# Order of requests, evictions and comparisons at the boundaries of a feed-forward stage

## What was changed

The requests of load_xT are issued at the top of unit 7 of a macro and no longer at its end. At the boundaries behind macros 4, 5 and 6 the four evictions come ahead of the first of the operands' rests and no longer behind it. In the first unit of a macro whose set before is a sparse one, the comparison with member 3 and the sums that follow it go behind C21.

```diff
@@ -589,6 +589,8 @@
                         load_down(k)
                 if n in (4, 5):
                     load_res(0, n - 4)
+                if f == BACK_UNIT and macro < MACROS - 1:
+                    load_xT(macro + 1)
                 if macro and f in (4, 6):
                     store_res(macro - 1, f // 2 - 2)
                 if macro and f in (5, 7):
@@ -610,8 +612,6 @@
                         load_half(macro + 1, LOAD_UNITS.index(f))
                     if f in STORE_UNITS:
                         store_turned(macro + 1, STORE_UNITS.index(f))
-                    if f == BACK_UNIT:
-                        load_xT(macro + 1)
 
@@ -1238,10 +1238,16 @@
             def compare(q):
                 need(dve, kept, 4 * q)
                 dve.wait_ge(ab_ok, q + 1)
-                for m in range(1, 4):
-                    first = 1 + m * (m - 1) // 2
-                    dve.tensor_tensor(cmp[:, first:first + m], ab[:, 0:m], ab[:, m:m + 1].broadcast_to([P, m, TOK]),
-                                      ALU.is_ge).then_inc(cmp_ok, 1)
+                for m in (1, 2):
+                    compare_with(m)
+
+            def compare_with(m):
+                first = 1 + m * (m - 1) // 2
+                dve.tensor_tensor(cmp[:, first:first + m], ab[:, 0:m], ab[:, m:m + 1].broadcast_to([P, m, TOK]),
+                                  ALU.is_ge).then_inc(cmp_ok, 1)
+
+            def compare_rest(q):
+                compare_with(3)
                 dve.wait_ge(cmp_ok, 3 * q + 2)
                 dve.tensor_tensor(cmp[:, 0], cmp[:, 1], cmp[:, 2], ALU.add).then_inc(win_ok, 1)
@@ -1270,11 +1276,15 @@
                     q = 2 * (s - 1 - SEL0) + u // 2
                     if u % 2 == 0:
                         compare(q)
+                        if u or place_in_macro(s):
+                            compare_rest(q)
                     else:
                         count_wins(q)
                         zero_losers(q, s - 1, u // 2, (0, 1))
 
             def select_late(s, u):
+                if s - 1 >= SEL0 and u == 0 and place_in_macro(s) == 0:
+                    compare_rest(2 * (s - 1 - SEL0))
                 if s - 1 >= SEL0 and u % 2:
                     zero_losers(2 * (s - 1 - SEL0) + u // 2, s - 1, u // 2, (3, 2))
 
@@ -1320,7 +1330,7 @@
                 if n + 1 in MACRO_FIRST and n + 1 < UNITS:
-                    first = 4 if macro < 4 else 1
+                    first = 4 if macro < 4 else 0
                     for i in range(first):
                         turned_rest(macro + 1, i)
                     for k in downs_after(n):
```

## The computation

```python
def _sparsify_2to4(h):
    g = h.reshape(B, S, I // 4, 4)
    a = jnp.abs(g)
    _, idx = jax.lax.top_k(a, 2)
    mask = (pos == idx[..., 0:1]) | (pos == idx[..., 1:2])
    return (g * mask.astype(g.dtype)).reshape(B, S, I)
...
    # end of _L0_attn_ref: the gated MLP, inner size 1408
    y = h @ gate_w
    gate, y = jnp.split(y, 2, axis=-1)
    h = gate * jax.nn.sigmoid(gate) * y @ down_w
    return residual + h
...
    # _L0_ffn_ref, hidden size 2048
    h = jax.nn.silu(jnp.einsum('bsh,hi->bsi', x, w_gate)) * jnp.einsum('bsh,hi->bsi', x, w_up)
    return jnp.einsum('bsi,ih->bsh', _sparsify_2to4(h), w_down)
...
x = x + _L0_attn_ref(_layernorm(x), ...)
x = x + _L0_ffn_ref(_layernorm(x), ...)
```

## The kernel as it stood

| what | value |
|---|---|
| time, median of 3 runs | 2608.76 us (2605.42 to 2613.22) |
| time of the profiled execution | 2608.08 us |
| its span | 2606.3 us |
| PE busy | 2569.8 us (99%) |
| DVE busy | 1607.3 us (62%) |
| POOL busy | 874.3 us (34%) |
| ACT busy | 758.9 us (29%) |
| stage<-xT_dram, issue to landing | 8.7 us |
| xT_dram<-stage, issue to landing | 5.0 us |
| WU<-wu_dram, WD<-wd_dram, issue to landing | 7.3 us, 5.3 us |

### Profiler output for the unedited kernel

The page is one execution under the profiler, slowest core; times in us unless marked ns, Lnnn a source line. Parts: engine busy times, 40 slices in busy tenths (PEclk is TensorE's granted clock), DMA queues, the critical chain, the costliest instruction groups (busy, mean ns, idle before and its releaser), DMA issues. The chain is left out here.

```text
span 2606.3 us, 33359 instructions
## 1 busy us (share of the span) xinstructions
PE 2569.8 (99%) x12792; PEld 2125.6 (82%) x12792; DVE 1607.3 (62%) x2256; ACT 758.9 (29%) x1104; POOL 874.3 (34%) x886
## 2 busy tenths in 40 slices
PE   7999999999999999999999999999999999999999
PEld 6888888888888888888887887888788788878887
DVE  6555445545455466655656546775887687676667
ACT  4333333333333332211213112222322322232222
POOL 1244434444444313424334233222222322222223
PEclk9999999999999999999999999999999999999999
DMA  5133333444544429779688696775577568645654
GB/s 168 66 118 129 123 139 113 120 126 128 134 113 126 128 98 328 248 254 307 219 294 267 241 304 217 274 258 206 210 268 240 198 226 289 220 169 222 236 196 137
DMA packets 286025, 511.94 MB, mean 196 GB/s; under 512 B 132944, under 2 KB 181200, under 8 KB 272080
## 3 DMA queue, kind: packets, MB, share of 16 engines
q1 hardware_dynamic: 285904, 510.35, 57.7%
HBM read 406.73 MB, written 103.55 MB: 196 GB/s over the span
## 5 line engine op out<-in xcount | busy, mean ns | idle before, releaser
L430 PE MATMUL ps<-XCh,WU 128*128 128x512 f32 x1512 | 589.6, 390 | 8.0 <-DVE U L1300 5.4
L431 PE MATMUL ps<-XCl,WU 128*128 128x512 f32 x1512 | 588.3, 389 | 0.0
L432 PE MATMUL ps<-XCh,WU 128*128 128x512 f32 x1512 | 588.3, 389 | 0.0
L740 POOL TENSOR_TENSOR hh<-C 128x512 f32<-128x512 f32 x108 | 152.1, 1408 | 805.0 <-ACT C L936 805.0
L731 POOL TENSOR_TENSOR UTl<-hh,UTh 128x512 fp32r<-128x512 f32 x216 | 294.6, 1384 | 337.0 <-ACT UTh L899 337.0
L430 PE MATMUL ps<-WD,UTh 128*128 128x512 f32 x864 | 338.4, 392 | 11.0 <-DVE res L1236 9.8
L430 PEld LDWEIGHTS ps<-XCh,WU 128*128 128x128 f32 x1512 | 283.8, 188 | 71.7 <-DVE U L1300 7.1
L432 PE MATMUL ps<-WD,UTl 128*128 128x512 f32 x864 | 337.4, 391 | 0.0
L431 PE MATMUL ps<-WD,UTh 128*128 128x512 f32 x864 | 337.4, 390 | 0.0
L432 PEld LDWEIGHTS ps<-XCh,WU 128*128 128x128 f32 x1512 | 283.8, 188 | 58.8
L431 PEld LDWEIGHTS ps<-XCl,WU 128*128 128x128 f32 x1512 | 283.9, 188 | 58.6
(11 more groups left out here) (137 smaller groups left out, 3766.4 us busy)
## 6 DMA issues: line engine op xcount, KB each, us to landing
WU<-wu_dram SPq DMA_DIRECT2D x108, 1792.0 KB, 7.3
WD<-wd_dram SPq DMA_DIRECT2D x216, 512.0 KB, 5.3
xT_dram<-stage SPq DMA_DIRECT2D x56, 256.0 KB, 5.0
stage<-xT_dram SPq DMA_DIRECT2D x56, 256.0 KB, 8.7
xt<-L_attn_hidden_states SPq DMA_DIRECT2D x32, 256.0 KB, 2.6
x_dram<-rc SPq DMA_DIRECT2D x32, 256.0 KB, 2.0
wu_dram<-stage SPq DMA_DIRECT2D x64, 128.0 KB, 2.2
wu_dram<-bl SPq DMA_DIRECT2D x64, 128.0 KB, 2.1
```

The costliest lines, as they stand in the source:

```text
L430: pe.matmul(dst, lh, rh, start=start, stop=False, skip_group_check=True)
L431: pe.matmul(dst, lh, rl, start=False, stop=False, skip_group_check=True)
L432: return pe.matmul(dst, ll, rh, start=False, stop=stop, skip_group_check=True)
L740: pool.tensor_tensor(hh[:, s % 2, u, 1], C21[:], C22[:], ALU.mult).then_inc(hh2_ok, 1)
```

## On the chip

Slower: a run takes 0.62% more time than it did.

The kernel after takes 2625.81 us (median of 6 runs, 2623.85 to 2633.95), and 6 runs of the kernel before beside it 2612.55 us (2605.42 to 2614.26). The ratio is 1.0062 with a 95% interval of 1.0045 to 1.0079: slower by 0.6% by this ratio (by the two medians alone 13.3 us, or 0.5%), where 0.4% faster was forecast. The profiled execution of after took 2625.7 us.

What follows compares the result with a forecast made beforehand. Feed-forward part taken as bound by TensorE, busy 99% of the span, so only gaps could be won: 6.3 + 4.5 + 1.0 = 11.8 us, less about 1 us, so 2608.8 - 10.8 = 2598 us, range 2592 to 2606 us.

Steps and rivals of the forecast that it cites:

- evictions ahead of the rests: At three macro boundaries, TensorE's 2.4 us waits for res shrink to about 0.3 us each: 6.3 us won.
- the comparison: Ahead of C12, moving the widest of three comparisons and its sums behind C21 frees most of TensorE's 1.4 us: 1 us.
- the transposed rows come sooner: Request moves about 9 us ahead, covering VectorE's waits for the rows and TensorE's four resulting waits for U2: 4.5 us won.
- less about 1 us for new small waits: Deduction from the 11.8 us sum of gains, for new small waits, place not given: about 1 us.
- its way to the other side: At seven boundaries, 2 MB queued ahead of WU and WD makes TensorE wait 3 to 5 us: about 2620 us; slower, chance 0.05.

## Looking back

### Why the prediction was wrong

**The main cause.** The eight reads of the next macro's transposed rows, 2 MB, were moved in the DMA queue from behind the down weights WD to ahead of them, and with them in the way WD came too late for TensorE. At the longest stall WD was requested 2.9 us later and was 16.9 us in flight and no longer 8.7 us. It had 6.1 us of slack in the kernel before, so TensorE waited 5.0 us. Over the run the waits for WD rose from 1.1 us to 23.7 us. With the reads at the new place but a quarter of their bytes, a probe that leaves rows out, the waits for WD were 3.0 us and the kernel took 2595.84 us beside 2610.07 us before; with the request moved alone and nothing else changed it took 2632.73 us. The bytes are not the whole delay: in the probe 6.7 us of the 11.1 us by which WD landed later were still there, since eight requests are issued ahead of it and two other reads of 1 MB, of res and xr, are bunched behind them; how much each of these costs was not separated. The 2 MB are what lifted the delay well above the slack.

**Right: evictions ahead of the rests, and the comparison.** The forecast for putting VectorE's four evictions ahead of the rests of the operands, and one comparison later, was 6.3 + 1.0 = 7.3 us. With these two parts alone the kernel took 2602.04 us, 8.0 us under before. The three waits of 2.4 us for res became at most 0.2 us each, and the 1.4 us for C12 vanished.

**Right: the transposed rows come sooner, and the waits for U2 go with them.** 4.5 us were forecast. VectorE's waits for these rows (40.5 us) and the 5.4 us that TensorE waited for U2 vanished both in the kernel after and with the request moved alone. It was the price of this part that was missed.

**Wrong: "less about 1 us for new small waits".** This is the term that failed. It measured 22.8 us of new waits, 22.6 us of them for WD, against 13.5 us won. The prediction did name the mechanism, as its way to the other side: 3 to 5 us of waiting for WU or WD at each of seven boundaries, about 2620 us. Seven stalls of 1.4 to 5.0 us came, all for WD and in the unit behind the requests, not at the boundary, and the time was 2625.81 us. What failed was the 1 us in the sum and the chance of 0.05 for the other side. The rows for a better price were at hand in the kernel before: the WD of the longest stall landed 6.1 us before it was needed there, and while the reads of the rows were served the DMA engines were full and moved 226 GB/s, at which 2.1 MB take about 9 us (an estimate). Putting 9 us of queue ahead of 6.1 us of slack had to show. The lateness of up to 0.4 us that WD had in four places before was elsewhere, at the ends of macros 0 to 3 (a macro is a stage of 1024 rows), and says nothing of this transfer.

**Not in the sum at all: the clock.** The busy time of TensorE grew by 8.1 us with the same matmuls. Behind the 5.0 us stall twelve matmuls started 0.427 us apart in place of 0.227 us, at a granted clock of 0.52 over that stretch. The mean granted clock went from 0.998 to 0.995, and with a quarter of the bytes it is 1.000. New waits (+22.8 us), old ones gone (-13.5 us) and the busy time (+8.1 us) make +17.4 us; the spans differ by 17.6 us.

**Other explanations that the runs exclude.** The new order on VectorE is not the cause: alone it wins 8.0 us. The sync engine's standing for the landing of the stores at the top of the unit is not, by itself: with that wait left there and the reads put back to the end of the unit the kernel took 2601.14 us. The 5.1 us of issuing eight reads are not enough by themselves: with a quarter of the bytes they are issued as slowly, and the stalls are nearly gone.

### What to carry to other kernels

A prefetch that is moved forward in a shared queue pushes back everything that it overtakes, and what is requested behind it in a bunch. So price it by the slack of the very transfer behind it: when it lands in the trace of before, when its first use starts, and how long the overtaking bytes occupy the queue at the rate that they showed there. Here 6.1 us of slack met about 9 us of queue. A median over all transfers hides this (5.3 us and 5.2 us for WD), and so does the lateness of other transfers of the same buffer. A gap of several microseconds on a TensorE that is otherwise full can cost more than its length, since the matmuls behind it can run at the lower clock.

### What the runs showed of the hardware that was not expected

- A stall of 5.0 us was followed by about 5 us at the lower clock: twelve matmuls of 512 columns 0.427 us apart, 2.4 us lost beside the stall. The stalls for WD of 2.8 to 3.7 us were followed by it too; of the four of 2.4 us in the two kernels one was and three were not, and the one of 2.1 us near the end was in both. So the length of a stall alone does not say what follows.
- The eight reads of the transposed rows kept the DMA engines fully busy at 226 to 228 GB/s, while the transfers behind them moved 408 GB/s at 97% busy: the same share of busy time is not the same number of bytes. The mean over the span is 195 GB/s.
- An engine that stood 3.3 us for a semaphore in the order of the requests cost nothing measurable (2601.14 us beside 2602.04 us), since the request for WU had to wait for the end of the products anyway.
